# A graph network kernel: small edge-record stages moved into the node pass, and the first edge stage reordered

## What was changed

`records`, `counts` and `records_by_src` are gone as stages, and `small_weights` no longer scatters. Their work becomes three generators, one for each of SyncE, GpSimd and VectorE, of which the node pass runs one piece a step: GpSimd from step 0 on, the other two from step 11 on. The neighbour columns are no longer turned by TensorE; they go to DRAM and back in the edge-major layout, element by element. The running count of the source order is read back by a transfer as well.

In `gat` three gather buffers replace two, the gather runs two groups ahead, the logits of group g+1 are taken before group g is lowered, and the join of group g-1 comes between lowering and message.

```diff
+    def errands_sp(sp):
+        for j, (rec_d, rec3, row_d, col) in enumerate(
+                ((m.rec_d, srec3, m.row_d, m.dstc), (m.rec2_d, srec32, m.row2_d, m.srcc))):
+            sp.wait_ge(moved[j], ET * 16)
+            sp.dma_start(rec3, rec_d.rearrange("(t q) c -> q t c", q=P)).then_inc(loaded[j], 16)
+            yield
...
+            sp.dma_start(by_edge(row_d[0, 1:EP + 1]), col[:, 1:ET + 1],
+                         allow_slow_non_contiguous=True).then_inc(wrote[j], 16)
...
+            sp.dma_start(prev, by_edge(row_d[0, 0:EP]),
+                         allow_slow_non_contiguous=True).then_inc(back[j], 16)
...
+    def errands_pool(pool):
...
+            for k in range(ET):
+                pool.indirect_dma_start(
+                    rec_d[:, :], bass.IndirectOffsetOnAxis(ap=m.ranks[j][:, k:k + 1], axis=0),
+                    m.recs[j][:, w * k:w * k + w], None).then_inc(moved[j], 16)
+                if k % 4 == 3:
+                    yield
...
+    def errands_dve(dve):
...
+        dve.wait_ge(loaded[0], 16)
+        dve.tensor_copy(m.dstc[:, 1:ET + 1], srec3[:, :, 1])
+        link(dve.tensor_copy(m.relc[:, :], srec3[:, :, 2]))
+        dve.sem_inc(cols[0], 1)
+        yield
+        yield
+        flag(0, m.dstc, m.posidx)      # waits for back[0]
+        yield
...
+        link(dve.tensor_tensor_scan(sF[0:R, :], sK[0:R, :], sA[0:R, :], 0.0, ALU.mult, ALU.add))
+        yield
+        link(dve.tensor_tensor_scan(sA[0:R, ::-1], keep_next[:, ::-1], sF[0:R, ::-1], 0.0,
+                                    ALU.mult, ALU.max))
+        yield
+        to_edge_major(dve, link, sA, sF, cnt)
+        dve.sem_inc(counted_all, 1)
+        yield
...
+        link(dve.tensor_tensor_scan(running, kp, m.onesf[0:1, 0:1].to_broadcast([1, EP]), 0.0,
+                                    ALU.mult, ALU.add))
...
+    SP_AT, POOL_AT, DVE_AT = 11, 0, 11
+
+    def go(errand, k, start):
+        if k >= start:
+            next(errand, None)
...
             for k in STEPS:
                 g = k + 1
                 if live(g):
                     x = tiles(whole(xin[g % NX], g), size(g))
                     pool.wait_ge(hs[0], g + 1)
                     plus(x, x, g, m.bias0_b, biased[0])
...
+                go(errand, k, POOL_AT)
                 if live(k):
                     pool.wait_ge(added[0], k + 1)
...
                 if live(k):
                     scale(1, k)
+                go(errand, k, DVE_AT)
                 if live(k - 1):
                     add(1, k - 1, prods, "t")
...
             def gather(g):
-                u = g % 2
-                after(pool, made, g - 1)
-                after(pool, joined, g - 1)
+                u = g % NR
+                after(pool, made, g - NR + 1)
+                after(pool, joined, g - NR + 1)
...
+            logit(0)
             for g in range(EG + 1):
                 if g < EG:
-                    logit(g)
+                    runmax(g)
+                if g + 1 < EG:
+                    logit(g + 1)
+                if g < EG:
+                    lower(g)
                 if g > 0:
                     join(g - 1)
                 if g < EG:
-                    runmax(g)
-                    lower(g)
                     message(g)
                     sums(g)
```

More of the change, by code:

```diff
@@ L518, in small_weights @@
         sem("sw_loaded"), sem("sw_summed"), sem("sw_mean"), sem("sw_drawn"), sem("sw_dve"))
-    moved, raws, flipped, cleared, blocks, stored = (
-        sem(f"sw_{k}", 0) for k in ("moved", "raws", "flipped", "cleared", "blocks", "stored"))
+    raws, flipped, cleared, blocks, stored = (
+        sem(f"sw_{k}", 0) for k in ("raws", "flipped", "cleared", "blocks", "stored"))
     nc.all_engine_barrier()
@@ L526, in _ @@
             pool.memset(bd, 0.0).then_inc(cleared, 1)
[L527 to L531, removed]
         @block.sync
@@ L606, in _ @@
             last.then_inc(flipped, 1)
[L609 to L683, removed]
@@ L686, in counts @@
[L686 to L739, removed]
-            for l in range(2):
-                to4 = m.coef[1 + l][:, :].rearrange("p (t b) -> p t b", b=NB)
-                comp = m.comps_b[:, l * R * NB:(l + 1) * R * NB].rearrange("p (r b) -> p b r", b=NB)
-                for b in range(NB):
-                    link(dve.tensor_tensor(by8(mixes), by8(oh),
-                                           comp[:, b, :].unsqueeze(1).to_broadcast([P, ET, R]),
-                                           ALU.mult))
-                    link(dve.tensor_reduce(to4[:, :, b], by8(mixes), AX_X, ALU.add))
-                dve.tensor_tensor(to4, to4, bc(sel, NB), ALU.mult)
-            dve.tensor_copy(spot, old3[:, :, 5])
-            link(dve.tensor_copy(valid, old3[:, :, 0]))
-            link(dve.tensor_scalar(far, spot, float(EP), None, ALU.is_lt))
[L752 to L756, removed]
@@ L760, in records_by_src @@
-def records_by_src(nc, sem, m):
-    cut = Carve(m.work)
-    lastc, far = cut(ET), cut(ET)
-    row, prev, nxt, last, keep, ends = cut(P), cut(P), cut(P), cut(P), cut(P), cut(4)
-    kp, cnt = cut(EP)[0:1, :], cut(EP)
-    psA, psL, psC = m.PS[0:ET, 0:P], m.PS[:, 512:512 + ET], m.PS[:, 1024:1024 + ET]
-    loaded, cleared, cols, turned, rowed = (sem(f"rs_{k}", 0) for k in
-                                            ("loaded", "cleared", "cols", "turned", "rowed"))
-    wrote, back, flags, flipped, dve_own = (sem("rs_wrote", 0), sem("rs_back", 0), sem("rs_flags", 0),
-                                            sem("rs_flipped", 0), sem("rs_dve"))
-    kept, kp_in, counted, drawn = (sem(f"rs_{k}", 0) for k in ("kept", "kp_in", "counted", "drawn"))
-    srec3 = m.srec2[:, :].rearrange("p (t c) -> p t c", c=8)
-    nc.all_engine_barrier()
-    with nc.Block() as block:
-        @block.gpsimd
-        def _(pool):
-            pool.memset(ends, -5.0).then_inc(cleared, 1)
-        @block.sync
-        def _(sp):
-            sp.dma_start(srec3, m.rec2_d.rearrange("(t q) c -> q t c", q=P)).then_inc(loaded, 16)
-            sp.wait_ge(cleared, 1)
-            sp.dma_start(m.row2_d[0:1, 0:1], ends[0:1, 0:1]).then_inc(wrote, 16)
-            sp.dma_start(m.row2_d[0:1, EP + 1:EP + 2], ends[0:1, 1:2]).then_inc(wrote, 16)
-            sp.wait_ge(rowed, 1)
-            sp.dma_start(m.row2_d[0, 1:EP + 1].rearrange("(t q) -> t q", q=P), row[0:ET, :])\
-                .then_inc(wrote, 16)
-            sp.wait_ge(wrote, 48)
-            sp.dma_start(prev[0:ET, :], m.row2_d[0, 0:EP].rearrange("(t q) -> t q", q=P))\
-                .then_inc(back, 16)
-            sp.dma_start(nxt[0:ET, :], m.row2_d[0, 2:EP + 2].rearrange("(t q) -> t q", q=P))\
-                .then_inc(back, 16)
-            sp.wait_ge(flags, 1)
-            sp.dma_start(m.row2_d[1, 0:EP].rearrange("(t q) -> t q", q=P), keep[0:ET, :])\
-                .then_inc(kept, 16)
-            sp.wait_ge(kept, 16)
-            sp.dma_start(kp, m.row2_d[1:2, 0:EP]).then_inc(kp_in, 16)
-            sp.wait_ge(kp_in, 16)
-        @block.vector
-        def _(dve):
-            link = Link(dve, dve_own)
-            dve.wait_ge(loaded, 16)
-            dve.memset(m.srcc[:, 0:1], -5.0)
-            dve.tensor_copy(m.srcc[:, 1:ET + 1], srec3[:, :, 0]).then_inc(cols, 1)
-            dve.wait_ge(back, 32)
-            dve.tensor_tensor(keep[0:ET, :], row[0:ET, :], prev[0:ET, :], ALU.is_equal)
-            dve.tensor_tensor(last[0:ET, :], row[0:ET, :], nxt[0:ET, :], ALU.not_equal)\
-                .then_inc(flags, 1)
-            dve.wait_ge(flipped, 1)
-            link(dve.tensor_copy(lastc, psL))
-            link(dve.tensor_scalar(far, lastc, -float(FAR), float(FAR), ALU.mult, ALU.add))
-            link(dve.tensor_tensor(lastc, lastc, m.srcc[:, 1:ET + 1], ALU.mult))
-            link(dve.tensor_tensor(lastc, lastc, far, ALU.add))
-            dve.tensor_copy(m.to_node[:, :], lastc)
-            dve.wait_ge(kp_in, 16)
-            dve.tensor_tensor_scan(cnt[0:1, :], kp, m.onesf[0:1, 0:1].to_broadcast([1, EP]), 0.0,
-                                   ALU.mult, ALU.add).then_inc(counted, 1)
-            dve.wait_ge(drawn, 1)
-            dve.reciprocal(m.inv[:, :], psC)
-        @block.scalar
-        def _(act):
-            act.wait_ge(turned, 1)
-            act.activation(row[0:ET, :], psA, ACT.Copy).then_inc(rowed, 1)
-        @block.tensor
-        def _(pe):
-            pe.wait_ge(cols, 1)
-            pe.transpose(psA, m.srcc[:, 1:ET + 1], m.ident[:, :]).then_inc(turned, 1)
-            pe.wait_ge(flags, 1)
-            pe.transpose(psL, last[0:ET, :], m.ident[0:ET, 0:ET]).then_inc(flipped, 1)
-            pe.wait_ge(counted, 1)
-            for t in range(ET):
-                done = pe.matmul(psC[:, t:t + 1], cnt[0:1, t * P:(t + 1) * P], m.onesf[0:1, 0:1],
-                                 start=True, stop=True)
-            done.then_inc(drawn, 1)
@@ L850, in nodes @@
     yrow = [cuth(GD) for _ in range(2)]
```

(244 more changed lines are left out.)

## The computation

```python
h = jnp.maximum(_layernorm(x), 0.0); x = x + gat(h, edge_index, edge_attr_64, ...)      # softmax over the edges of a node
h = jnp.maximum(_layernorm(x), 0.0); x = x + rgcn_block(h, src, dst, edge_type_8, edge_weight)
h = jnp.maximum(_layernorm(x), 0.0); x = x + rgcn_basis_twice(edge_type_8, h, comps, bases, roots, biases)
h = jnp.maximum(_layernorm(x), 0.0); x = x + h @ W1.T + b1 + mean_over_edges(h) @ W2.T + b2
...
cnt = jax.ops.segment_sum(jnp.ones_like(seg), edge_type * N + dst, num_segments=R * N)   # edges per (relation, node)
a = leaky_relu(a_src[src] + a_dst[dst] + a_edge)
ex = jnp.exp(a - segment_max(a, dst)[dst]); alpha = ex / (segment_sum(ex, dst)[dst] + 1e-16)
```

## Where the time went without the edit

| stretch, us | stage | TensorE | VectorE | ScalarE | GpSimd | granted clock |
|---|---|---|---|---|---|---|
| 0 to 190 | constants, sort_edges | 97.42 | 144.96 | 19.58 | 5.03 | 0.99 |
| 190 to 318 | small_weights, records, counts | 3.77 | 57.49 | 0.38 | 49.47 | 0.50 |
| 318 to 1081 | nodes | 711.91 | 526.33 | 512.39 | 315.61 | 0.98 |
| 1081 to 1124 | records_by_src | 17.94 | 12.58 | 0.27 | 0.11 | 0.50 |
| 1124 to 1375 | gat | 101.53 | 169.08 | 40.02 | 113.12 | 0.53 |
| 1375 to end | the other edge stages | 758.41 | 509.73 | 194.84 | 324.44 | 0.89 |

### Profiler output for the unedited kernel

The page is one execution under the profiler, slowest core; times in us unless marked ns, Lnnn a source line. Parts: engine busy times, 40 slices in busy tenths (PEclk is TensorE's granted clock), DMA queues, the critical chain, the costliest instruction groups (busy, mean ns, idle before and its releaser), DMA issues. The chain is left out here.

```text
span 2366.0 us, 24950 instructions
## 1 busy us (share of the span) xinstructions
PE 1691.0 (71%) x7509; PEld 1178.1 (50%) x7509; DVE 1420.2 (60%) x3866; ACT 767.5 (32%) x1351; POOL 807.8 (34%) x631
## 2 busy tenths in 40 slices
PE   3661029999999999995245449999599959994333
PEld 2450026777777777774123226555355535553223
DVE  4892566777777777753477747654266627874222
ACT  0010026667676776761111115444111101111000
POOL 0006214444444444430644351100531042312776
PEclk9995559999999999996555569999799979997667
DMA  4002014444444444431434331211321121111322
GB/s 115 0 0 64 14 72 172 163 176 166 180 178 165 168 175 174 168 131 32 118 107 124 96 116 45 71 45 36 111 85 63 45 80 52 60 46 43 125 87 75
DMA packets 94784, 233.32 MB, mean 99 GB/s; under 512 B 26180, under 2 KB 52149, under 8 KB 88758
## 3 DMA queue, kind: packets, MB, share of 16 engines
q1 hardware_dynamic: 72268, 175.44, 20.6%
q0 software_dynamic: 22400, 56.46, 8.2%
HBM read 92.21 MB, written 142.02 MB: 99 GB/s over the span
## 5 line engine op out<-in xcount | busy, mean ns | idle before, releaser
L1979 PE MATMUL PS<-xs,big 128*128 128x512 f32 x640 | 286.6, 602 | 0.0
L948 POOL TENSOR_TENSOR xs<-xs,bias_b 128x1024 f32<-128x1024 f32 (+1 forms) x40 | 92.7, 2317 | 393.6 <-ACT xs L451 393.6
L1979 PEld LDWEIGHTS PS<-xs,big 128*128 128x128 f32 x640 | 121.1, 194 | 138.5 <-issue 138.4
L469 PE MATMUL PS<-ident,big 128*128 128x128 f32 x400 | 65.9, 319 | 164.1 <-DMA big<-H_d,srec 116.0
L496 PE MATMUL PS<-hT,wr 128*128 128x512 f32 (+1 forms) x400 | 179.3, 591 | 3.1 <-ACT hT L1640 2.2
L1106 PE MATMUL PS<-w,hT 128*128 128x272 f32 x632 | 162.5, 401 | 10.4 <-ACT hT L1041 10.4
L487 PE MATMUL PS<-wr,h 128*128 128x256 f32 x628 | 145.0, 384 | 23.3 <-ACT h L1062 23.3
L1118 PE MATMUL PS<-w1t,h 128*128 128x256 f32 x628 | 148.4, 379 | 0.6 <-ACT h L1041 0.6
L469 PEld LDWEIGHTS PS<-ident,big 128*128 128x128 f32 x400 | 55.4, 165 | 179.3 <-DMA big<-H_d,srec 120.0
L487 PEld LDWEIGHTS PS<-wr,h 128*128 128x128 f32 x628 | 116.0, 190 | 46.2 <-issue 32.0
L1697 PE MATMUL PS<-big,xs 128*128 128x512 f32 x320 | 139.0, 592 | 0.0
(11 more groups left out here) (287 smaller groups left out, 3565.6 us busy)
## 6 DMA issues: line engine op xcount, KB each, us to landing
xt_d<-xh SPq DMA_DIRECT2D x39, 1056.0 KB, 3.9
xs<-in_x SPq DMA_DIRECT2D x39, 512.0 KB, 4.2
hn_d<-xh SPq DMA_DIRECT2D x39, 512.0 KB
yn_d<-xh SPq DMA_DIRECT2D x39, 512.0 KB, 3.0
out<-xs SPq DMA_DIRECT2D x39, 512.0 KB, 2.9
hn_d<-big SPq DMA_DIRECT2D x10, 512.0 KB, 4.8
hn_d<-h SPq DMA_DIRECT2D x10, 512.0 KB, 3.8
rt_d<-big SPq DMA_DIRECT2D x10, 512.0 KB
```

What stands on the lines that cost most here:

```text
L469: last = pe.transpose(ps[:, k * 512 + t * P:k * 512 + (t + 1) * P], r[:, k * P:(k + 1) * P], m.ident[:, :])
L948: pool.tensor_tensor(out, x, row.unsqueeze(1).to_broadcast([P, n, D]), ALU.add)\
L1979: last = pe.matmul(ps[:, z * 512:(z + 1) * 512], rT[g % 2][:, c * 512 + t * P:c * 512 + (t + 1) * P], wb[:, c * NB * D + z * 512:c * NB * ...
```

## On the chip

New time over old: 0.9891, so faster.

The changed kernel takes 2340.48 us (median of 4 runs, 2336.64 to 2345.57) against 2367.44 us before; the ratio is 0.9891, with a 95% interval of 0.9871 to 0.991. It is faster by 27 us, a third of the 81 us that were forecast, and outside the range of 2240 to 2330 us.

A forecast was written before the change was run, and what follows sets the result against it. Serial chains and transfers were taken to bound the kernel around the node pass, a busy TensorE fed by VectorE with little play inside it. From 2367.44 us, 165 removed and about 83 added gave 2286 us, between 2240 and 2330.

The forecast's parts named there:

- The stages that left: Around the node pass: about 102 us go ahead of it, and almost all 43 us of the source records' stage.
- that scatters push the bias additions onto VectorE's small operations: Node pass: four GpSimd scatters a step for 20 steps delay VectorE, up to 2.4 us a step, 20 in all.
- The waits for transfers: Node pass: two VectorE waits for transfers that SyncE issues later in the same step add about 16 us.
- The strongest way to the other side: Node pass: ten element-by-element transfers each hold SyncE's queue a whole step, 185 us more, about 2470 us; slower: chance 0.04.
- The pass of the changed kernel starts 103.7 us earlier: Ahead of the node pass: it should start near 216 us instead of 318, so about 102 us go.
- The source records' stage: Behind the node pass: removing this stage gives almost all of its 43 us.
- gat takes 19.0 us a group: In gat: 19 us a group instead of 21.85, less a longer start, saves about 20 us of 251.
- A scan: Node pass: three scans of 10.81 us are added, each some 9 us beyond the play.
- the scans, the transposition and the small pieces: Node pass additions: three scans some 9 us each beyond the play, transposition about 5, small pieces some 15.

## Afterwards

### Why the prediction missed the range, though the direction held

**The main cause.** The stages that left gave what was forecast; the node pass gave most of it back. The largest part came from GpSimd's bunches of four scatters, which stood ahead of the two bias additions that end its step. With the same scatters behind the additions the kernel takes 2283.7 us instead of 2340.5: this placing alone costs 56.8 us. That is the step that failed: the prediction named the mechanism, that scatters push the bias additions onto VectorE's small operations, bounded it by "up to 2.4 us a step", and then took 20 us in all for 20 steps. The bound was too low as well: 20 steps of 2.4 us are 48. It came from an operation of the kernel before that took 2.26 us beside one addition, and that wait already stood in its steps of 18.53 us; what the scatters added was a second addition, 56.8 / 20 = 2.8 us a step.

**How it costs.** The four scatters take 5.8 us in the step shown (357.21 to 362.97 us), so both bias additions (2.36 and 2.35 us, one right behind the other) fall on VectorE's small normalization operations instead of one. An operation of 0.16 us then ends after 5.26 us, where it took 2.2 us before. Its result goes to ScalarE, whose drains free the accumulator that TensorE's transposes need; ScalarE's wait grows from 2.2 to 5.3 us, TensorE's transposes wait 3.1 us for ScalarE, where in the kernel before they waited for nothing, and steps with scatters alone go from 18.53 us to 21.0 to 22.2. The chain VectorE, ScalarE, TensorE had no play for it. The Trainium skill, SBUF — State Buffer, section "Who interferes with whom", says that a VectorE instruction with two inputs in SBUF contends with a GpSimd instruction that reads SBUF, and that issue order decides who blocks. The trace agrees where an addition starts first: 2.24 us for an operation that began 0.13 us behind it. That two additions in a row can keep VectorE out for both is the trace's: 4.42 us for an operation that began 0.28 us behind the first.

**The waits for transfers were too small: 16 us taken, 43 measured.** The prediction took two waits of VectorE for transfers that SyncE issues later in the same step. The step in which VectorE waits for the sorted records cost 10.2 us more than before, near the forecast. The step in which it waits for the neighbours cost 32.7 more: the readers of the columns that go to DRAM element by element could be issued only 35.5 us after the first write, as SyncE spent 30.5 of these in its own issues, 18.64 in one store, and waited 4.7 for the writes to land. Moving VectorE's side work one and two steps later gave 30.5 us (2310.0 us); what stayed is a wait of 12.3 us for a load of x that stood in SyncE's queue behind a store held for 18.76 us. With the scatters moved as well that wait was 17.2 us.

**The strongest way to the other side was half right.** The prediction feared that each of ten element-by-element transfers of 5,120 elements would hold SyncE's queue for a step, 185 us. The queue is held, but not for a step each: 18.6 to 19.4 us at the store behind the two first writes, issued together, and 2 to 11 us at stores behind the later transfers. Loads are issued three steps ahead, and with VectorE's side work moved its waits for them come to 18.5 us in the pass, 26.1 with the scatters moved as well; 12.3 and 17.2 of these are behind the first hold. The DMA packets grew from 94,784 to 145,696, about ten times 5,120. The Trainium skill, DMA: Bandwidth & Descriptors, section "Rules for kernel authors", says that a last dimension that isn't contiguous becomes one descriptor per element; the count agrees.

**What was right.** The pass of the changed kernel starts 103.7 us earlier (102 forecast). The source records' stage gave 40.2 us (43). gat takes 19.0 us a group (19) and gave 17.3 us in the trace (20); alone it gave 22.1 us, with an interval of 0.66% to 1.08%, that is 16 to 26 us. A scan costs its step 9.1 us beyond 18.53 where no scatters stand beside it (9 of its 10.81 forecast). With both moves, of the scatters and of VectorE's side work, the kernel takes 2253.6 us, and the pass is 49.5 us longer than before the change. Of these 16.5 stand in the step with the late load and 33 in the scans, the transposition and the small pieces, for which 47 were forecast. That the kernel with the scatters moved alone comes out at 2283.7 us, beside the 2286 forecast, is luck: its two waits still stand, and the pieces cost less than taken.

**What stays open.** No run wrote the columns in whole rows from the side work, so the 12 to 17 us of the held queue are read from traces and not undone by an edit. The same 3,464 matmuls of the pass kept TensorE busy for 747.0 us at a mean granted clock of 0.93, against 711.9 us at 0.98 before; with both moves it was 723.5 us at 0.97. The prediction had no term for it, and no run separates it from the waits.

### What to carry to other kernels

Filling an engine's idle time with side work costs nothing only if it shifts nothing that another engine will meet: place it behind the engine's last instruction of the step, not ahead of the next one, and look at which operations of the neighbour the shifted ones will then fall on. When side work is split over queues, let a consumer stand at least one full step behind the issue of its transfer, and more where the transfer goes by single elements. When a mechanism is named with a bound per step and the chain it hits has no play, the sum takes at least the bound, and the bound counts all that may newly meet, not what meets already.

### What the runs showed of the hardware

- A VectorE operation held by GpSimd isn't always let in between two GpSimd additions that follow each other at once: one of 0.16 us that began 0.28 us behind the first addition took 4.42 us, to the end of the second (297.32 us of the changed kernel). One that began 0.07 us before the second addition passed in 0.16 us (327.82 us with the scatters moved).
- It goes the other way too: a scatter of 0.96 us took 1.96 us where a VectorE addition with both inputs in SBUF had begun 0.12 us earlier (358.37 and 358.49 us). With the scatters moved, one that began 0.20 us behind a scan of 10.80 us took 11.39 us (594.58 and 594.78 us).
- Behind two writes of 5,120 single elements each the next ordinary store spent 18.6 to 19.4 us in its issue in all four traces; behind later such transfers it was 2 to 11 us.
